# Prologue and attention of a fused group-norm, attention and gating kernel: work reordered and moved between engines

### What does this kernel compute?

```python
# x: (4, 64, 64, 1024) f32; _gn: group norm with 32 groups over the last axis
def L0(x, w_in, w_qk, w_out, rel_bias):          # B=4, c=64, f=64, T=1024, h=8
    xi = einsum('bcft,hc->bhft', x, w_in)         # mix 64 channels to 8 heads
    xr = xi.reshape(B, 512, T)
    v  = xr.reshape(B, 8, 64, T).transpose(0, 1, 3, 2)
    qk = einsum('bct,dc->bdt', xr, w_qk).reshape(B, 8, 128, T).transpose(0, 1, 3, 2)
    q, k = qk[..., :64], qk[..., 64:]
    sim  = (einsum('bhnd,bhmd->bhnm', q, k) + relative_bias) * 64 ** -0.5
    out  = einsum('bhnm,bhmd->bhnd', softmax(sim), v).transpose(0, 1, 3, 2)
    return einsum('bhft,ch->bcft', out, w_out)
def L1(c, W, b, thr):
    gated = c * sigmoid(c @ W.T + b)
    return where(abs(gated) < thr, 0, gated)
x = x + L0(_gn(x), ...)
x = x + L1(_gn(x), ...)
```

### What does the change do?

The edits, in program order:

- Prologue: a group's transposes run behind that group's own mixes and squares (not behind the next group's); the last transposes come after the sum of squares, and ScalarE copies them out. The first head's query and key weights have a semaphore of their own, and their rest is computed ahead of the moments. VectorE normalises five blocks (before: four), GpSimd three.
- Projections: both halves of the next head's projection stand at the head's start (before: one at slot 0, one at slot 3).
- The float16 heads of q and k were copied into QA and KA by VectorE. For head 0 ScalarE now writes them straight from PSUM, for head 1 VectorE still copies, for heads 2 to 7 a DMA copies them.
- The row of maxima was written by VectorE (two masked products per head). For heads 1 to 7 ScalarE copies it to a small tile and a DMA writes it as one row.
- The rests of exp on GpSimd are those of j = 1, 3, 5 (before 0, 1, 3). The heads and rests of W are spread over heads 0 to 7, and four loads of x_own move from ScalarE's queue to SyncE's.

```diff
-POOL_J = (0, 1, 3)
+POOL_J = (1, 3, 5)
+W_HEADS = {(0, 3): 0} | {(h - 1, 5): h for h in range(1, 8)}
+W_RESTS = {(0, 7): 0, (7, 3): 7} | {(h, 0): h for h in range(1, 7)}
 DVE_J = tuple(j for j in range(TB) if j not in POOL_J)
...
-DVE_NORM = 4
+DVE_NORM = (0, 1, 2, 4, 5)
+POOL_NORM = (3, 6, 7)
...
+            wq = w_qk.rearrange("(k p) d -> p k d", p=P)
+            for i, (a, z) in enumerate(((0, P), (P, 2 * HF))):
+                sp.dma_start(wqk_in[:, :, a:z], wq[:, :, a:z]).then_inc(wqk_ld[i], 16)
...
+            def copy_heads(h, half):
+
+                cols = slice(half * CH, (half + 1) * CH)
+                sp.wait_ge(qk_hi, 2 * h + half + 1)
+                sp.dma_start(QA[h % 2][0:64, cols], QB[h % 2][0:64, cols]).then_inc(qk_cp[half], 16)
+                sp.dma_start(KA[h % 2][0:64, cols], KB[h % 2][64:P, cols]).then_inc(qk_cp[half], 16)
+
+            def load_row(h):
+
+                sp.wait_ge(mrow_cp, h)
+                sp.dma_start(QA[h % 2][MROW:MROW + 1, :], mrow[h % 2][:, :]).then_inc(row_ld, 16)
+
...
+            load_head(2, lambda: load_row(1))
             for h in range(2, NH):
-                load_head(h, True)
+                copy_heads(h, 0)
+                copy_heads(h, 1)
+                if h < NH - 1:
+                    load_head(h + 1, lambda: load_row(h))
+                else:
+                    load_row(h)
+            for k in range(TB // 2):
+                sp.wait_ge(w_lo, 2 * k + 2)
+                sp.dma_start(xT[:, k, :], own[:, k, :]).then_inc(xo_ld, 16)
             for p in range(PIECES):
...
                 if g == 0:
                     setup_products()
-                else:
-                    squares_of(g - 1)
-                    transpose_job(g - 1)
-            transpose_job(NG - 1)
-            squares_of(NG - 1)
+                squares_of(g)
+                if g < NG - 1:
+                    transpose_job(g)
             pe.wait_ge(sq_dve, len(DVE_SQ))
             sum_squares(acc, True).then_inc(sums_rdy, 1)
+            transpose_job(NG - 1)
 
...
+                if h >= 2 and half:
+                    pe.wait_ge(mrow_cp, h - 1)
...
+                        if h == 0:
+                            pe.wait_ge(qk_first, half + 1)
+                        else:
+                            pe.wait_ge(qk_hi, h * 2 + half + 1)
+                            pe.wait_ge(qk_lo, h * 2 + half + 1)
+                        if h >= 2:
+                            pe.wait_ge(qk_cp[half], 32 * (h - 1))
...
+                        if cur:
+                            pe.wait_ge(row_ld, 16 * cur)
+                        else:
+                            pe.wait_ge(row_rdy, half + 1)
...
-                        if nxt is not None and 3 * j + q in PROJ and nxt != 1:
-                            project(nxt, PROJ[3 * j + q])
+                        if nxt is not None and 3 * j + q == 0 and nxt != 1:
+                            for half in range(2):
...
-                if n % TG == 1 and n >= TG:
-                    copy_mixed(n // TG - 1)
-            copy_mixed(NG - 1)
-            act.wait_ge(wqk_ld, 32)
+                if n % TG == TG - 1:
+                    copy_mixed(n // TG)
+            act.wait_ge(wqk_ld[0], 16)
             nc.scalar.activation(wqkH[:, :, 0:P], wqk_in[:, :, 0:P], ACT.Copy, scale=WQK_UP).then_inc(wq_hi, 1)
-            end_phase(act, 1)
+            act.wait_ge(tr_rdy, NG)
+            for dst, src in job_parts(NG - 1):
...
+                if h == 0:
+                    nc.scalar.activation(QA[s][0:64, cols], src[0:64, :], ACT.Copy, scale=1.0 / WQK_UP)
+                    nc.scalar.activation(KA[s][0:64, cols], src[64:P, :], ACT.Copy, scale=1.0 / WQK_UP).then_inc(qk_first, 1)
...
+            def max_row(h):
+
+                act.wait_ge(m_rdy, h * MUSES + MUSES)
+                if h >= 3:
+                    act.wait_ge(row_ld, 16 * (h - 2))
+                nc.scalar.activation(mrow[h % 2][:, :], mbank(h, MUSES - 1)[0:TB, 0:P], ACT.Copy, scale=-1.0).then_inc(mrow_cp, 1)
...
                     if nxt is not None and j == 0:
-                        qk_heads(nxt, 0)
+                        for half in range(2):
+                            qk_heads(nxt, half)
                     if not (prev is None and j < 2):
                         wait_rest(act, cur if j >= 2 else prev, (j - 2) % TB)
-                    if nxt is not None and j == 1:
-                        qk_heads(nxt, 1)
...
-                    if cur == 6 and j == 2:
-
-                        act.wait_ge(w_lo, TB)
-                        for k in range(TB // 2):
-                            act.dma_start(xT[:, k, :], own[:, k, :]).then_inc(xo_ld, 16)
-                    if 1 <= cur <= 4 and j in (4, 6):
-                        w_head(2 * (cur - 1) + j // 2 - 2)
+                    if (cur, j) in W_HEADS:
+                        w_head(W_HEADS[cur, j])
                     if nxt is None:
                         turned(3 * j + 2 - EARLY)
-
-            def wqk_head(h):
-
...
+            dve.wait_ge(wq_hi, 1)
+            nc.vector.scalar_tensor_tensor(out=wqkL[:, :, 0:P], in0=wqk_in[:, :, 0:P], scalar=WQK_UP, in1=wqkH[:, :, 0:P],
+                                           op0=ALU.mult, op1=ALU.subtract).then_inc(wq_lo, 1)
             dve.wait_ge(sums_rdy, 1)
             step(nc.vector.tensor_reduce(accr[:, :], pair(4).rearrange("p (g t) -> p g t", g=NGRP), AX.X, ALU.add))
             nc.vector.tensor_scalar(accg[:, 0, :], accr[:, :], stat[:, 0:1], None, ALU.mult)
             nc.vector.tensor_scalar(accg[:, 1, :], accr[:, :], stat[:, 1:2], None, ALU.mult).then_inc(mom_rdy, 1)
-            job(NG - 1)
             dve.sem_inc(m_free, 2)
-            end_phase(dve, 1)
 
...
+            for k in DVE_NORM:
                 row = xrT[:, k, :].rearrange("p (f h) -> p f h", h=NH)
                 nc.vector.scalar_tensor_tensor(out=row, in0=row, scalar=rstd[:, k:k + 1],
                                                in1=off[:, k, :].unsqueeze(1).to_broadcast((P, NF, NH)),
                                                op0=ALU.mult, op1=ALU.add).then_inc(xn_dve, 1)
-            dve.wait_ge(wq_hi, 1)
-            nc.vector.scalar_tensor_tensor(out=wqkL[:, :, 0:P], in0=wqk_in[:, :, 0:P], scalar=WQK_UP, in1=wqkH[:, :, 0:P],
-                                           op0=ALU.mult, op1=ALU.subtract).then_inc(wq_lo, 1)
             dve.wait_ge(late_ld, 32)
             bias_rows(0)
             for n in range(2 * CB):
...
-                nc.vector.tensor_copy(QA[s][0:64, cols], QB[s][0:64, cols])
-                nc.vector.tensor_copy(KA[s][0:64, cols], KB[s][64:P, cols])
+                if h == 1:
+                    nc.vector.tensor_copy(QA[s][0:64, cols], QB[s][0:64, cols])
+                    nc.vector.tensor_copy(KA[s][0:64, cols], KB[s][64:P, cols])
...
+                if u == MUSES - 1 and h:
+                    dve.sem_inc(m_free, 1)
+                    return
...
-                        if nxt is not None and 3 * j + q in PROJ:
-                            qk_rests(nxt, PROJ[3 * j + q])
...
-                    if j in (0, TB - 1) and 2 <= cur <= 5:
-                        w_rest(2 * (cur - 2) + j // (TB - 1))
+                    if (cur, j) in W_RESTS:
+                        w_rest(W_RESTS[cur, j])
+                    if nxt is not None and j == 0:
+                        for half in range(2):
+                            qk_rests(nxt, half)
 
```

More of the change, by code:

```diff
@@ L151, in build @@
         nmr = sb("nmr", [P, TB], F32)
+        mrow = [sb(f"max_row{s}", [TB, P], F16) for s in range(2)]
         mxp = sb("mxp", [P, TB, 2], F32)
@@ L283, in build @@
         s_rdy, e_done, hi_done, lo_done, pv_done = (sem(n) for n in ("scores_ready", "exp_done", "p_head", "p_rest", "pv_done"))
-        pj_rdy = sem("qk_projected")
+        qk_cp = [sem(f"qk_head_copied{s}") for s in range(2)]
+        mrow_cp, row_ld = sem("max_row_copied"), sem("max_row_loaded")
+        pj_rdy, qk_first = sem("qk_projected"), sem("first_qk_for_maxima")
         qk_lo, lo_pool, base_rdy = sem("qk_rest"), sem("p_rest_pool"), sem("bias_rows")
@@ L314, in end_phase @@
             alone(eng)
-        PROJ = {0: 0, 3: 1}
         SLOTS = {6 + k: k for k in range(MUSES - 1)}
@@ L378, in piece, with job_parts @@
             return n // TB, n % TB, a, z
+        def job_parts(g):
+            src = pair(6).rearrange("p (k j w q) -> p k j w q", k=TB, j=TG, w=2)
+            return [(dst[:, :, :].rearrange("p k (b j s q) -> p k b j s q", b=CB, j=TG, s=2)[:, :, g // 2, :, g % 2, :],
+                     src[:, :, :, w, :]) for w, dst in enumerate((xrT, yT))]
         own = x_own.rearrange("(k p) n -> p k n", p=P)
@@ L424, in load_head @@
                     sp.dma_start(DM[s][:, side * 192:side * 192 + 192].unsqueeze(1), hankel(src)).then_inc(dm_ld[s], 16)
-                if waits:
+                if between is not None:
+                    between()
+                if h >= 2:
```

(65 more changed lines are left out.)

19 lines of the change are left out of this document (8 added, 11 removed).

### Where does the old version spend its time?

One profiled execution on the slowest core, in us unless ns is written; L12 is line 12 of the kernel. 1 busy time (PEld: TensorE's weight loads), 2 busy tenths in 40 slices (PEclk: granted clock), 3 DMA queues, 4 the chain that ended last, 5 costly groups with the idle time before them and its releaser, 6 DMA issues.

```text
span 549.3 us, 8600 instructions; the slowest of 8 cores (543.7 to 549.3 us)
## 1 busy us (share of the span) xinstructions
PE 474.5 (86%) x3394; PEld 255.4 (46%) x3394; DVE 382.4 (70%) x580; ACT 305.9 (56%) x447; POOL 178.1 (32%) x124
## 2 busy tenths in 40 slices
PE   1889748789897979979798789579999999999996
PEld 0334334345554646545455568424444444444444
DVE  2695579978889898989899847897664444443324
ACT  3677527577686776757665785583333333333222
POOL 0000025442434334242434341023544443434222
PEclk9999869999899998989899999789999999999999
DMA  8999639911010010101000800000111111111111
GB/s 224 346 326 330 222 35 214 376 52 23 1 23 1 1 22 2 23 2 23 1 16 22 285 2 1 1 0 20 57 40 57 40 57 39 57 39 49 48 58 59
DMA packets 19849, 43.91 MB, mean 80 GB/s; under 512 B 7888, under 2 KB 8912, under 8 KB 18784
## 3 DMA queue, kind: packets, MB, share of 16 engines
q1 hardware_dynamic: 19232, 39.16, 23.4%
q10 hardware_dynamic: 576, 4.19, 2.3%
HBM read 34.93 MB, written 8.42 MB: 79 GB/s over the span
## 4 chain that ended last, share of the span: by engine, by line
PE 63%; DVE 22%; ACT 6%; issue 5%; DMA 2%; ACTq 1%; POOL 0%; SPq 0%; DVEq 0%
PE ps L724 30%; DVE area L1124 4%; PE ps L545 4%; PE ps L569 4%; PE ps L498 4%; PE ps L616 3%; DVE mxp L1107 3%; PE ps L592 3%; PE ps L593 3%; PE ps L503 3%; ACT area L824 3%; PE ps L698 2%; DMA xT<-x 2%; PE ps L597 2%; DVE area L1098 2%
## 5 line engine op out<-in xcount | busy, mean ns | idle before, releaser
L724 PE MATMUL ps<-area,WH 128*128 128x512 f16 (+1 forms) x528 | 152.8, 373 | 1.3 <-DVE area L1252 1.3
L911 POOL TENSOR_TENSOR area<-area 128x1024 f16<-128x1024 f32 x24 | 56.3, 2347 | 137.5 <-ACT area L824 137.5
L724 PE MATMUL ps<-area,WL 128*128 128x512 f16 (+1 forms) x264 | 98.4, 373 | 0.0
L824 ACT ACTIVATE area<-area 128x1024 f16<-128x1024 f32 x64 | 67.8, 1059 | 43.4 <-PE ps L618 42.8
L1107 DVE TENSOR_REDUCE mxp<-ps 128x1 f32<-128x512 f32 x128 | 82.8, 682 | 13.2 <-PE ps L572 11.9
L814 ACT ACTIVATE area<-ps 128x512 f32<-128x512 f32 x128 | 71.9, 596 | 19.3 <-PE ps L597 12.9
L724 PEld LDWEIGHTS ps<-area,WH 128*128 128x128 f16 x528 | 51.4, 98 | 61.1 <-DVE area L1252 2.7
L959 POOL TENSOR_TENSOR yT<-xrT,xT 128x512 f32<-128x512 f32 (+1 forms) x32 | 40.0, 1251 | 82.1 <-DVE xrT L1268 82.1
L616 PE MATMUL ps<-area 128*128 128x129 f16 x512 | 58.4, 220 | 8.2 <-DVE xrT L1137 6.6
L569 PE MATMUL ps<-area 112*128 112x512 f16 x128 | 50.5, 400 | 17.1 <-DVE area L1098 11.3
L1266 DVE TENSOR_TENSOR xrT<-area,yT 128x512 f32<-128x512 f32 (+1 forms) x33 | 29.7, 899 | 45.5 <-ACT yT L881 44.9
(11 more groups left out here) (154 smaller groups left out, 749.9 us busy)
## 6 DMA issues: line engine op xcount, KB each, us to landing
xT<-x SPq DMA_DIRECT2D x16, 1024.0 KB, 18.5
out<-yT SPq DMA_DIRECT2D x31, 256.0 KB, 2.4
xT<-W SPq DMA_DIRECT2D x2, 2048.0 KB, 19.7
xT<-x_own SPq DMA_DIRECT2D x4, 1024.0 KB, 23.1
xT<-x_own ACTq DMA_DIRECT2D x4, 1024.0 KB, 12.1
WL<-w_qk SPq DMA_DIRECT2D x1, 1792.0 KB, 20.9
area<-bias_vectors SPq DMA_DIRECT2D x16, 96.0 KB, 3.0
area<-bias_vectors SPq DMA_DIRECT2D x16, 48.0 KB, 3.6
```

Source lines behind the costliest of these rows:

```text
L724: mm = pe.matmul(bank(n % 4)[:, 0:z - a], wp[:, k, e * P:(e + 1) * P], gp[s][:, k, a:z], start=(k == 0 and l == 0), stop=(k == TB - 1 and ...
L824: nc.scalar.activation(Phi[j % 2], P32[j % 2], ACT.Copy).then_inc(hi_done, 1)
L911: nc.gpsimd.tensor_tensor(Plo[j % 2], P32[j % 2], Phi[j % 2], ALU.subtract).then_inc(lo_pool, 1)
```

### What were the times without the change?

| | |
|---|---|
| time, median of 3 | 549.17 us (549.12 to 549.5) |
| profiled execution: time, span of its slowest core | 551.11 us, 549.3 us |
| spans of the 8 cores | 543.7 to 549.3 us |
| busy: TensorE, VectorE, ScalarE, GpSimd | 474.5, 382.4, 305.9, 178.1 us |
| 0 to 80 us: TensorE, VectorE busy; DMA share | 69.35, 47.08 us; 0.93 then 0.69 |
| 380 to 549 us: TensorE, VectorE busy | 164.14, 77.01 us of 169 |

### What did the forecast say?

In attention TensorE and VectorE were taken to bind together, waiting mostly on each other, and in the prologue a plain chain: 549.2 - 12 (attention) - 5 (prologue) = 532 us, range 523 to 543 us.

### Faster or slower?

Change in run time: -2.7%.

The changed kernel took 534.66 us (median of 5 executions, 534.34 to 576.12) against 549.42 us for the kernel before in the same measurement: a ratio of 0.9727, 95% interval 0.9708 to 0.9746. That is 14.8 us less. In the two longest executions (575.04 and 576.12 us) the cores of one die had a mean granted clock of 0.87 to 0.88. Therefore the experiments are read head by head and core by core.

A forecast was written before the change was run, and what follows sets the result against it.

The forecast's parts named there:

- the attention: Attention heads: 1.5 to 2 us less per head over seven heads, about 12 us.
- the prologue: Prologue, a plain chain: copies, weights' rest and transposes leave the path, one normalised block is added; about 5 us less.
- 2.4 us of VectorE's work: Per head: two masked products, 1.28 us, and for heads 2 to 7 four copies of 0.29 us leave VectorE.
- the step by which the work counts by its duration: Attention: 2.4 us of work taken from VectorE per head was expected to give 1.5 to 2 us per head.
- the spread of W's rests: Attention: rests of W are spread while one rest of exp moves to the head's start; no size given.
- a fixed cap of 27 us: Attention: TensorE's work stays the same, and its own 27 us per head caps the gain.
- The projections in a row: Head's start: both delay the first exp by about one projection, but the second no longer cuts in later.
- Hidden, except for the row of head 7: DMAs for copies and row have a projection or several slots before their readers; head 7's row has no projection ahead.
- The strongest way to a slower kernel: Projections in a row, 5.2 us, starve ScalarE; maximum row's DMAs add about 2 us per head: 556 us; slower 0.07.
- The fifth normalised block: Prologue: one more normalised block on VectorE costs a quarter of 4.77 us, 1.2 us.
- head 0's four copies: Prologue: of four copies of head 0, each like the 1.17 us one, about 3 us leave the path.
- the transposes that had stood ahead of the sum of squares: Prologue: transposes now follow the sum of squares, completing about 5 us; the last group's copies leave the chain, 0.60 us.

### Why was the prediction right, and where it was not?

The forecast was 532 us in a range of 523 to 543 us, and 534.66 us was measured. Direction and size held. That the total came within 3 us is in part luck: the attention was to give 12 us and gave 7.5, the prologue 5 and gave 8, and the two misses largely cancel.

**The main cause.** The 14.8 us are, by the medians over the cores, 8 us of prologue plus 11 us of attention heads less 3.6 us that the last head gives back. The heads were long because VectorE had so much to do between a head's last maximum and the last read of the previous head's output sums that TensorE idled 2.7 us there (1.8 us for the rests of q and k, 0.9 us for that last read) and then ran at half its clock for about 3 us. The change shortened that path from 14.6 to 12.5 us and the idle there to 0.9 us, and the dip vanished: 30.7 to 28.5 us a head, the clock from 0.94 to 1.00. Of these 2.2 us, 1.7 us are TensorE's own matmuls at the full clock; its idle time in a whole head fell only from 3.3 to 2.9 us. With the row of maxima and the copies put back on VectorE and W's parts where they had stood, all together, the dip returned and such a head took 30.1 to 30.4 us on seven of eight cores.

**The heads, step by step.** The forecast counted 2.4 us of VectorE's work taken out per head and expected 1.5 to 2 us from each of seven heads, 12 us. The sum was close, 11.1 us, but the step by which the work counts by its duration failed, and what the clock gives back was not among the terms. With the row alone put back on VectorE (1.28 us) the heads stayed at 28.5 us; with the copies alone (1.14 us), and with W's parts alone (one more rest of 1.22 us in a head), too. Each fits into 2.0 us for which VectorE waits for ScalarE; the three together are 3.6 us and overflow it. Pairs were not run. And the gain was uneven: 2.2 us in the four stretches between 156 and 280 us that had rests of W at their start; in the one that had none, nothing on four cores (28.3 before, 28.5 after) and 1.1 us on the four that had the dip there too (29.6). The edit that the forecast mentioned only in passing, the spread of W's rests, belongs to the decisive sum. GpSimd had a share as well: it held up one rest of W on that path by 0.9 us (2.17 against 1.23 us). With GpSimd's three rests of exp put back to j = 0, 1, 3 alone, a head took 28.8 us. TensorE's work per head was taken as a fixed cap of 27 us; 1.7 us of it was the slow clock, and it is 25.6 us now.

**The projections in a row.** The forecast gave them no term in its sum. They were worth little, but not nothing: with the second half put back to its old place the heads took 28.7 to 28.9 us, and the kernel 549.39 us beside 546.62 us.

**The last head.** "Hidden, except for the row of head 7" was right as a mechanism and missing as a number: the sum put this term at nothing. It cost 3.6 us: 1.83 us of DMA, ScalarE's copy and the issue before it, and the slow clock after TensorE's idle. With the row put back on VectorE this stretch was 52.7 us and not 56.3 us, the other heads stayed at 28.5 us, and the kernel took 541.9 us beside 546.6 us for the changed one (measured on another chip; 546.5 us for the kernel with the copies put back on the same chip). So of the forecast's 12 us of attention 7.5 us arrived. The strongest way to a slower kernel that the forecast named, DMA round trips of 2 us in every head, did not happen (its 556 us does not follow exactly either: seven heads give 558 us with the prologue's 5 us kept): the other rows have both halves of a projection, 5.2 us, in front of their reader.

**The prologue.** 5 us were forecast and 8 us measured. The fifth normalised block cost 0.7 us (4.77 to 5.44 us) and not 1.2 us, the rest of the weights left the path (1.7 us), and head 0's four copies likewise, of which two at 1.16 us stood between the maxima. The mis-sized term was the transposes that had stood ahead of the sum of squares with their copies and waits: the forecast had 0.6 us for a copy and about 0.9 us left over for the transposes, and they measured 3.9 us up to the start of the reduction. These shares are read from the two traces; no run took the prologue's edits apart. The kernel with the row, the copies, W's parts, GpSimd's share and the place of the projections all undone, and the prologue's edits kept, was 8.2 us faster than the kernel before on cores with a low clock (543.1 against 551.3 us).

**What stays open.** The 14.8 us were measured on one chip. On a second one the changed kernel took 546.62 us and the kernel before 554.25 us: 7.6 us, a ratio of 0.989 (0.982 to 0.996). In the profiled execution there four cores of the changed kernel had a granted clock of 0.81 from about 83 to about 245 us, and so a mean clock of 0.91 to 0.92. Over all executions 22 of its 32 cores had a mean clock of 0.90 to 0.93, and 30 of the 104 of the kernel before. The kernel with only the prologue's edits had it on 30 of 32, so the rebuilt attention is not needed for it; whether the prologue's edits bring it about, and how, was not found. On such cores the rebuilt attention brings nothing: the median core needs 543.8 us with it and 543.1 us without. Why the last stretch between two heads' maxima took 27.8 us with the row, the copies and W's parts undone, less than the 28.5 us of the changed kernel, wasn't isolated either. The waits show where: TensorE waited 2.0 us for VectorE's maxima in a head of the changed kernel and 0.6 us there, and 0.9 us against 1.6 us for the previous head's output sums.

### What carries over to other kernels?

Work put on an engine is free as far as the engine waits on that path anyway, and taking it off again gains nothing there; add up the durations between two hand-overs, subtract its idle time, and price parts jointly. A TensorE idle in one place, such as the 2.7 us here, can cost twice: once as idle and once as the slower matmuls behind it, which were 1.1 to 1.7 us a head. A value that goes round by a DMA needs a reader that is busy with something else each time: the last pass of a pipeline has no next pass to hide it, so leave that pass on the direct path.

### What did the runs show of the hardware?

- **The clock dips after an idle of TensorE.** With the row of maxima, the copies and W's parts put back together, TensorE idled 2.4 us between 256 and 260 us, and had 0.50 from 260 to 262 us while fully busy; at such a level a 512-column matmul of the chain counts 0.43 us, and 0.22 us at 1.00. After an idle of 0.9 us in the changed kernel there was no dip. Nor does it come each time: on core 6 of the same execution TensorE idled 2.4 us in the same 4 us, the clock stayed at 1.00, and that head took 29.0 us and not 30.1 to 30.4 us. The Trainium skill, "TensorE: Matmul & The Clock Gate", section "What's actually happening", says that the slow state is the default and activity releases it; the trace agrees for the falls to 0.50 after 203, 260 and 296 us (kernel before, this one, and the changed kernel's last head), each right behind an idle.
- **VectorE and GpSimd hold each other up.** The rest of the first weights (128x512) took 1.75 us on VectorE while GpSimd's four additions ran (76.59 to 83.20 us on core 5 of the kernel before), and 0.69 us in the changed kernel, where GpSimd was idle. In the changed kernel's first head a difference of a microsecond decides. On core 1 GpSimd starts its rest just before VectorE's, and VectorE's takes 3.13 us; on core 5 it starts after, and VectorE's takes 1.23 us:

```profile
103.18 2.12 POOL L966 TENSOR_TENSOR area<-area 128x1024 f16<-128x1024 f32 x1 [8.73 <-ACT area L888]
```

```profile
103.25 3.13 DVE L1183 TENSOR_TENSOR area<-area 128x1024 f16<-128x1024 f32 x1
```

```profile
103.26 1.23 DVE L1183 TENSOR_TENSOR area<-area 128x1024 f16<-128x1024 f32 x1
...
107.36 1.23 DVE L1183 TENSOR_TENSOR area<-area 128x1024 f16<-128x1024 f32 x1 [0.21 <-ACT area L888]
```

  GpSimd starts first on cores 1, 2 and 6 and on no other. These three took 25.8 to 26.1 us from the last maximum of head 0 to that of head 1 and the others 22.7 us, and they are the slowest cores of the execution. The Trainium skill, "SBUF — State Buffer", section "SBUF: two separate sides", describes a port pair that the two engines take exclusively for a whole instruction, when VectorE has two SBUF inputs; the 3.13 us, which is GpSimd's 2.12 us and then about the 1.23 us that it needs alone, agree with it.
- **A third clock level.** In the later measurement of the changed kernel 0.81 held from about 83 to about 245 us, but for about 3 us at 0.50 near 100 us, on cores 2, 3, 6 and 7 and not on 0, 1, 4 and 5 of the same execution. A head took 31.2 us there and 28.5 us at 1.00. The Trainium skill, "TensorE: Matmul & The Clock Gate", section "Seeing it yourself", tells of a level of 81.2% that takes a whole die at a time under load; here two cores of each die had it and two had not, and it ended at about 245 us while the matmuls went on. The measurement decides for this kernel.
